# The first pair of score banks of each row exponentiated bank by bank

## The edit

The first pair of each row is exponentiated as two passes of one bank, with a row sum for each, and the second pair as before in one pass; a row now signals `exp_done` three times and has three partial sums. TensorE's waits count accordingly: into a pair last read by a first pair it waits before each of its banks, into one last read by a second pair it waits before the first bank alone.

```diff
-    EXPS = 2
+    EXPS = 3
...
+    def exps_of_rows(rows):
+        return EXPS * rows
+
+    def exps_of_pairs(pairs):
+        return pairs + (pairs + 1) // 2
...
                     of_pair = 2 * UNITS * h + 2 * r + j - (2 if h > 0 and r == SUM_SLOT + 1 else 3)
-                    if bank % 2 == 0:
-                        need(pe, exp_done, of_pair + 1)
+                    one_bank = of_pair % 2 == 0 and bank % 2 == 0
+                    if of_pair >= 0 and (bank % 2 == 0 or of_pair % 2 == 0):
+                        pe.wait_ge(exp_done, exps_of_pairs(of_pair + 1) - (1 if one_bank else 0))
...
-                pe.wait_ge(exp_done, EXPS * (UNITS * (h + 1) + SUM_SLOT))
+                pe.wait_ge(exp_done, exps_of_rows(UNITS * (h + 1) + SUM_SLOT))
...
                 if j == 0:
                     act.wait_ge(max_ready, UNITS * h + r + 1)
                     buffer_free(h, r)
+                if j == 0:
+                    for bank in range(2):
+                        act.activation(probs[:, buffer(h, r), bank * BANK:(bank + 1) * BANK], score_bank(h, r, bank), ACT.Exp,
+                                       bias=negmax[:, r % 2:r % 2 + 1], scale=1.0,
+                                       accum_out=rowsum[:, r % 4, bank:bank + 1]).then_inc(exp_done, 1)
+                    return
                 act.activation(probs[:, buffer(h, r), j * PAIR:(j + 1) * PAIR], score_pair(h, r, j), ACT.Exp,
                                bias=negmax[:, r % 2:r % 2 + 1], scale=1.0,
-                               accum_out=rowsum[:, r % 4, j:j + 1]).then_inc(exp_done, 1)
+                               accum_out=rowsum[:, r % 4, EXPS - 1:EXPS]).then_inc(exp_done, 1)
...
-                dve.wait_ge(exp_done, 2 * EXPS * sums_of_pair(h, u))
+                dve.wait_ge(exp_done, exps_of_rows(2 * sums_of_pair(h, u)))
                 two = slice(u % 4, u % 4 + 2)
                 dve.tensor_reduce(total[:, two], rowsum[:, two, :], AX_X, ALU.add).then_inc(sum_step, 1)
```

More of the change, by code:

```diff
@@ L916, in sum_last_unit @@
                 sum_rows(last_sums, rinv[:, u % RING:u % RING + 1], probs[:, buffer(LAST, u), :], start, stop).then_inc(c_added, 1)
-            exps = EXPS * UNITS * HEADS
+            exps = exps_of_rows(UNITS * HEADS)
             pairs = UNITS * HEADS // 2
@@ L1466, in last_row_sum @@
             def last_row_sum(u):
-                dve.wait_ge(exp_done, EXPS * (UNITS * LAST + u + 1))
+                dve.wait_ge(exp_done, exps_of_rows(UNITS * LAST + u + 1))
                 one = slice(u % 4, u % 4 + 1)
```

## The program it belongs to

```python
def _L0_attn_ref(x, w_qkv, w_o):        # x: 1 x 2048 x 256
    qkv = jnp.einsum('bsh,hf->bsf', x, w_qkv).reshape(b, s, 3, 16, 128)
    ...
    scores = jnp.einsum('bhqd,bhkd->bhqk', q, k) / jnp.sqrt(jnp.float32(128))
    probs = jax.nn.softmax(scores, axis=-1)
    values = jnp.einsum('bhqk,bhkd->bhkd', probs, v)
    return jnp.einsum('bsf,fh->bsh', values.transpose(0, 2, 1, 3).reshape(b, s, 2048), w_o)

x = x + _layernorm(_L0_attn_ref(_layernorm(x), w_qkv, w_o))
x = x + _layernorm(_L0_ffn_ref(_layernorm(x), w1, b1, w2, b2))   # ternary weights, gelu
```

## The kernel as it stood

| | value |
|---|---|
| median of 3 runs | 1257.77 us |
| profiled execution | 1258.45 us, span 1256.7 us |
| TensorE matmul busy | 1230.3 us (98%) |
| TensorE weight load busy | 1002.2 us (80%) |
| VectorE busy | 1012.3 us (81%) |
| ScalarE busy | 974.6 us (78%) |
| GpSimd busy | 1063.7 us (85%) |
| granted TensorE clock | 0.998 of full |

### Profiler output for the unedited kernel

How to read it: one execution, slowest core, us unless ns; L and a number is a source line. 1 busy time by engine, 2 the same in 40 slices (tenths; PEclk the granted TensorE clock), 3 DMA queues, 4 the chain that set the end, 5 groups by cost and what they waited for, 6 DMA issues and landing times.

```text
span 1256.7 us, 18367 instructions
## 1 busy us (share of the span) xinstructions
PE 1230.3 (98%) x6320; PEld 1002.2 (80%) x6320; DVE 1012.3 (81%) x2244; ACT 974.6 (78%) x1505; POOL 1063.7 (85%) x662
## 2 busy tenths in 40 slices
PE   8889999999999999999999999999999999898998
PEld 7677878788787878787887878787878877687998
DVE  6878888788887888887888879887878888687453
ACT  6787888787888878887878778787878788684664
POOL 5599989899988989888989998899989998684664
PEclk9999999999999999999999999999999999999999
DMA  4473727365463627454564636264544636464001
GB/s 118 102 155 67 146 53 149 75 128 105 99 131 66 135 51 149 82 123 101 107 122 87 134 67 142 53 147 76 128 101 94 134 81 122 94 150 143 9 26 35
DMA packets 69797, 128.45 MB, mean 102 GB/s; under 512 B 34700, under 2 KB 55052, under 8 KB 57032
## 3 DMA queue, kind: packets, MB, share of 16 engines
q0 software_dynamic: 14800, 103.82, 40.4%
q1 hardware_dynamic: 54904, 23.46, 7.2%
HBM read 21.23 MB, written 6.41 MB: 22 GB/s over the span
## 4 chain that ended last, share of the span: by engine, by line
POOL 49%; DMA 27%; PE 14%; issue 7%; DVE 2%; ACT 1%; POOLq 0%; DVEq 0%
DMA dma_sum<-probs 26%; POOL pool_sum L523 18%; PE ps_s L639 9%; POOL probs L509 8%; POOL dma_sum L528 5%; PE ps_x L639 4%; POOL dma_sum L517 3%; POOL dma_sum L509 2%; POOL tmp L486 1%; POOL tmp L485 1%; POOL tmp L488 1%; POOL tmp L492 1%; POOL quantised L498 1%; POOL tmp L490 1%; POOL wv_lo L443 1%
## 5 line engine op out<-in xcount | busy, mean ns | idle before, releaser
L1286 DVE TENSOR_REDUCE qmax<-ps_s 128x1 f32<-128x512 f32 x1024 | 684.8, 686 | 156.0 <-PE ps_s L639 155.0
L1051 ACT ACTIVATE probs<-ps_s,negmax 128x1024 f32<-128x1024 f32 x512 | 567.2, 1115 | 213.4 <-DVE negmax L1290 213.3
L523 POOL TENSOR_TENSOR pool_sum<-probs,pool_sum 128x2048 f32<-128x2048 f32 x95 | 466.0, 4905 | 6.1 <-ACT probs L1060 6.1
L639 PE MATMUL ps_s<-k_hi,q_hi 128*128 128x512 f32 x1024 | 408.4, 399 | 10.0 <-ACT probs L1051 10.0
L639 PE MATMUL ps_s<-k_lo,q_hi 128*128 128x512 f32 x1024 | 400.2, 391 | 0.0
L639 PE MATMUL ps_s<-k_hi,q_lo 128*128 128x512 f32 x1024 | 399.8, 390 | 0.0
L639 PEld LDWEIGHTS ps_s<-k_hi,q_hi 128*128 128x128 f32 x1024 | 192.4, 188 | 78.2 <-ACT probs L1051 33.8
L639 PEld LDWEIGHTS ps_s<-k_hi,q_lo 128*128 128x128 f32 x1024 | 192.5, 188 | 42.1
L639 PEld LDWEIGHTS ps_s<-k_lo,q_hi 128*128 128x128 f32 x1024 | 192.7, 188 | 35.5
L509 POOL TENSOR_SCALAR probs<-probs,rinv 128x2048 f32<-128x2048 f32 x95 | 209.9, 2209 | 5.0 <-DVE rinv L1301 4.9
L1060 ACT ACTIVATE probs<-probs,rinv 128x2048 f32<-128x2048 f32 x95 | 190.8, 2009 | 0.0
(11 more groups left out here) (190 smaller groups left out, 1940.5 us busy)
## 6 DMA issues: line engine op xcount, KB each, us to landing
dma_sum<-probs POOLq DMA_DIRECT2D x95, 1024.0 KB, 7.0
w_quantised<-quantised POOLq DMA_DIRECT2D x12, 296.0 KB, 2.8
acc<-in_x SPq DMA_DIRECT2D x4, 512.0 KB, 5.6
wq_raw<-in_w_qk SPq DMA_DIRECT2D x16, 128.0 KB, 2.5
wk_raw<-in_w_qk SPq DMA_DIRECT2D x16, 128.0 KB, 2.8
wv_raw<-in_w_v SPq DMA_DIRECT2D x16, 128.0 KB, 7.7
wo_raw<-in_w_o SPq DMA_DIRECT2D x16, 128.0 KB, 7.4
ffn_raw<-in_w SPq DMA_DIRECT2D x8, 256.0 KB, 3.2
```

The lines of the kernel that those rows point to most:

```text
L523: pool.tensor_tensor(pool_sum[:, :], probs[:, buffer(h, u), :], pool_sum[:, :], ALU.add).then_inc(pool_added, 1)
L639: ins = pe.matmul(ps, a, b, start=first and i == 0, stop=last and i == n - 1)
L1051: act.activation(probs[:, buffer(h, r), j * PAIR:(j + 1) * PAIR], score_pair(h, r, j), ACT.Exp, bias=negmax[:, r % 2:r % 2 + 1], scale=1.0 ...
L1286: dve.tensor_reduce(qmax[:, r % 2, bank:bank + 1], score_bank(h, r, bank), AX_X, ALU.max).then_inc(qmax_done, 1)
```

## On the chip

The edit cost 0.59% of the run time.

The changed kernel takes 1264.42 us (median of 5 runs, 1264.08 to 1264.72) against 1257.86 us for the kernel before in the same session (1256.8 to 1260.52): ratio 1.0059, 95% interval 1.0043 to 1.0075. It is slower by about 6.6 us. The profiled execution has a span of 1262.6 us (before: 1256.7) at a granted clock of 0.999.

The account below looks back on a forecast made before the run. The prediction took TensorE to set the pace: 15 x 0.24 = 3.6 us from one wait a head and about 1 us from irregular stalls, summed as 1257.8 - 4.4 = 1253.4 us, range 1249.8 to 1257.9.

Parts of the forecast that it names:

- That TensorE sets the pace: Over the sixteen heads TensorE is busy almost without a break, while VectorE, ScalarE and GpSimd have idle time inside a head.
- the forecast gain of 4.4 us: Whole kernel: shorter TensorE waits for exponentials take the time from 1257.8 to 1253.4 us.
- The waits removed: TensorE's 0.39 us wait at 612.42, once a head, goes as the pair's first half frees 0.5 us earlier; 0.24 us saved.
- 3.6 us and about 1 us: Gains: 15 x 0.24 us from the removed wait, and about 1 us from irregular stalls of the first and last head.
- That the 0.86 us stop after the column sums isn't ScalarE's: Same in every head; exponential ended about 0.45 us before the load; taken for the sum matmuls' drain and left in.
- The cost on ScalarE: One more start and accumulator read in each row, 0.05 to 0.15 us, 13 to 38 us over 256 rows.
- Off the path: ScalarE's added 13 to 38 us costs no time, against 213 us in which it waits for the row maximum.
- strongest way to the other side: After a 2 us scaling, late second pairs cause one or two 0.2 us TensorE waits a head; about 1261 us; slower 0.11.

## Afterwards

### Why the prediction was wrong

**Main cause.** The change made the kernel slower (1264.4 against 1257.9 us) because two single-bank exponentials with a row sum each hold ScalarE 1.33 us from start to start, where one pass over the pair held it 1.09 us. That delays the second pair of the row by 0.24 us, and by up to 0.5 us where ScalarE goes from one row through a 2 us scaling straight into the next. TensorE loads into that pair two rows later, and at five places in a head it had only 0.05 to 0.25 us to spare. So five new waits arise in each head, 1.3 us of lost matmul starts against 0.6 us saved; a head takes 70.07 us in place of 69.4. With the split kept and the earlier release taken away the kernel took 1290.5 us, which shows that ScalarE's added time costs and the release pays; with the release kept and the two row sums left out, which cuts the pair to 1.14 us, it took 1255.8 us.

**That TensorE sets the pace** (the prediction's first step) held, nearly. With a quarter of GpSimd's additions removed the heads kept their 69.39 and 70.07 us. But GpSimd is right behind: with the cheaper split the heads fell to 68.94 us, and after a few of them TensorE began to wait for GpSimd's joined sums, which brought the next eight back to 69.41 us. This suggests that the forecast gain of 4.4 us would not have shown in full even if the split had cost nothing; no run shows that case, and this floor was not in the sum.

**The waits removed** were under-counted. The prediction took one place a head and 0.24 us (0.23 measured); there were three, 0.62 us. The other two followed short matmuls and left idle times too small for a list of waits, and show only in the distance between matmul starts. This error went the other way. The terms as given, 3.6 us and about 1 us, make 4.6 and not the 4.4 of the sum, which changes nothing in the outcome.

**That the 0.86 us stop after the column sums isn't ScalarE's** held: it is 0.86 us in every kernel traced here, although ScalarE's passes moved. What makes it stays open; the draining of the sum matmuls, which the prediction took for it, was not tested.

**The cost on ScalarE** was mis-sized, 0.05 to 0.15 us a row against 0.24 measured. The prediction gave no working for its size; the only 512-column time that it read was that of a copy of the queries, which lets its successor start after 0.47 us. The exponential of 512 columns does so after 0.57 us, and its accumulator read adds 0.09; two of each make 1.32 to 1.33 us, against 1.00 + 0.09 for the pair. The lengths of the records differ by another amount: 2 x 0.687 us against 1.115 us, 0.26 us more without the accumulator read. The Trainium skill, in "ScalarE: Activation LUTs", section "Rules for kernel authors", budgets about 0.3 us for each activation beside about 0.83 ns for each element. The traces agree nearly with it as the length of a record, 0.26 us for one more activation. An estimate by that page's figure, 0.3 us a row, would have come closer than 0.05 to 0.15. But the engine is held only 0.14 us longer by the second start, and 0.24 us is reached only with the second accumulator read.

**"Off the path" was the step that failed.** The prediction set 13 to 38 us of added work against 213 us that ScalarE waits for row maxima, and dropped it. Those waits lie almost all in the rows without a scaling: of 111 starts that follow a scaling, 15 waited for a row maximum, 7.3 us of the 213 in all. After the other scalings ScalarE is behind and has no slack. What had to be compared was the delay with the margin at each release, which the same trace showed: 0.25, 0.25, 0.05, 0.21 and 0.25 us at the second pairs of rows 5, 7, 11, 14 and 15. The added time lay on TensorE's path at these five places. The prediction did name this mechanism, as its strongest way to the other side, with one or two waits a head and 1261 us; there were five, and it was given a chance of 0.11. The Trainium skill's "Perfetto Trace Analysis", section "Optimizing Scalar/DVE Operations", suggests that breaking up instructions may let work finish sooner where an engine isn't saturated but causes bubbles. Here ScalarE was at 78%, and the split did end three stops of 0.62 us together and made five others of 1.3 us together.

**What hid a part.** The loss had grown to 9.4 us by the start of the last head but one. In the last head 3.6 us of it went away again. TensorE waits there for value weights that GpSimd splits late, 3.58 us before and 1.09 us after, which is 2.5 us. After the longer stop the granted clock of the kernel before was 0.50 for about 3 us, which cost it another 1.6 us, and the changed kernel kept 1.00; its own new waits took about 0.5 us back. With GpSimd relieved in both kernels they took 1254.8 and 1264.1 us, 9.3 us apart.

### What to carry to other kernels

Splitting an instruction to release its first half sooner makes what follows it on that engine later by one more start (here 0.14 us, and 0.09 more for an accumulator read), until the engine next has to wait. Before such a change, list every release of that engine with the margin to its consumer, above all where the engine is behind; a sum of idle time over the kernel says nothing about them. And look for stops of a pipelined TensorE in the distance between matmul starts, not only among its waits, and see which engine would be next if they went.

### What the runs showed of the hardware

A 512-column exponential from PSUM lets the next start after 0.57 us, with or without a row sum, and a 512-column copy after 0.47 us, though their records differ less (0.69 and 0.60 us). The length of a record isn't the time for which it holds the engine, and the price of one function isn't that of another at the same shape. A semaphore wait of TensorE that is already met costs nothing measurable: 16 more a head left the head period at 69.41 us against 69.39 over thirteen heads.

A stop of TensorE can cost more than its length. In the kernel before, the granted clock was 0.50, the 1.2 GHz level, for about 3 us, beginning about 1 us after a stop of 3.58 us, and matmul starts lay 0.43 us apart in place of 0.23. In the kernel whose split passes had no row sums it fell within a stop of 5.36 us and stayed at 0.50 for the 4.9 us behind it. After stops of 1.09 and 1.31 us it stayed at 1.00, and once it did so after 3.60 us too, in the kernel before with 16 more waits a head.
